# A graph network and a scanned block on one core: the first layer's sum moved into the stage that makes the count strips

**Profile.** One profiled execution on the slowest core, in us unless ns is written; L12 is line 12 of the kernel. 1 busy time (PEld: TensorE's weight loads), 2 busy tenths in 40 slices (PEclk: granted clock), 3 DMA queues, 4 the chain that ended last, 5 costly groups with the idle time before them and its releaser, 6 DMA issues. The chain is left out here.

```text
span 4082.3 us, 74221 instructions
## 1 busy us (share of the span) xinstructions
PE 3757.9 (92%) x21504; PEld 2515.2 (62%) x21505; DVE 2399.4 (59%) x7167; ACT 1635.4 (40%) x2438; POOL 1959.7 (48%) x1738
## 2 busy tenths in 40 slices
PE   0378877799999999999999998999999999999999
PEld 0245545444444444444444446888888888888888
DVE  3699999422222222222455556777777777777776
ACT  0266666311111111111000005666666666666665
POOL 1466676211111111111232336777777777777776
PEclk8699999899999999999999998999999999999999
DMA  6144444433333333332545442000000000000001
GB/s 140 51 130 136 139 130 145 164 137 142 142 131 121 142 142 141 130 138 107 188 176 183 169 147 69 0 0 0 0 0 0 0 0 0 0 0 0 0 0 63
DMA packets 189523, 357.62 MB, mean 88 GB/s; under 512 B 122515, under 2 KB 164229, under 8 KB 164384
## 3 DMA queue, kind: packets, MB, share of 16 engines
q1 hardware_dynamic: 150458, 261.73, 19.4%
q10 hardware_dynamic: 26118, 93.89, 5.9%
q0 software_dynamic: 12896, 1.38, 0.7%
HBM read 261.99 MB, written 94.93 MB: 87 GB/s over the span
## 5 line engine op out<-in xcount | busy, mean ns | idle before, releaser
L1538 PE MATMUL h_ps<-w_scan,zt 128*128 128x256 f32 x5880 | 1409.8, 380 | 0.0
L1538 PEld LDWEIGHTS h_ps<-w_scan,zt 128*128 128x128 f32 x5880 | 1055.8, 191 | 106.8
L1168 PE MATMUL acc<-h_split,strips 128*128 128x512 f16 x4802 | 1048.3, 380 | 20.3 <-DMA strips<-count_tab 19.1
L1469 DVE SCALAR_TENSOR_TENSOR state<-h_ps,zrs,b_up 128x256 f32 (+1 forms) x1421 | 620.6, 472 | 392.8 <-PE h_ps L1538 392.7
L1504 POOL TENSOR_TENSOR h<-h,state 128x1792 f32<-128x1792 f32 x210 | 837.7, 3989 | 2.5 <-ACT h L1435 2.5
L1168 PEld LDWEIGHTS acc<-h_split,strips 128*128 128x128 f16 x4802 | 470.1, 98 | 585.7 <-DMA strips<-count_tab 13.6
L1230 ACT ACTIVATE low<-acc 128x256 f32<-128x256 f32 x147 | 56.3, 383 | 1482.6 <-PE acc L1168 1482.6
L588 PE MATMUL win_ps<-hot_key,hot_src 128*128 128x294 f16 x2156 | 383.9, 313 | 167.8 <-DVE hot_key L559 135.2
L1168 PE MATMUL acc<-state,strips 128*128 128x512 f16 x2401 | 528.0, 380 | 6.9 <-DMA strips<-count_tab 5.7
L1448 ACT ACTIVATE z<-h 128x1792 f32<-128x1792 f32 x210 | 356.7, 1698 | 413.8 <-POOL h L1504 413.8
L1299 DVE TENSOR_TENSOR total<-acc,low 128x256 f32<-128x256 f32 x147 | 62.4, 424 | 771.2 <-POOL low L1352 771.2
(11 more groups left out here) (147 smaller groups left out, 2400.8 us busy)
## 6 DMA issues: line engine op xcount, KB each, us to landing
strips<-count_tab SPq DMA_DIRECT2D x147, 1568.0 KB, 6.5
count_tab<-strip ACTq DMA_DIRECT2D x49, 1568.0 KB, 5.4
ev<-key_tab SPq DMA_DIRECT2D x686, 2.0 KB, 1.7
ev<-key_tab POOLq DMA_DIRECT2D x392, 2.0 KB, 1.9
resid_tab<-yb ACTq DMA_DIRECT2D x49, 128.0 KB, 6.6
resid<-resid_tab SPq DMA_DIRECT2D x1, 6272.0 KB, 22.4
state<-in_x_dram SPq DMA_DIRECT2D x1, 6144.0 KB
x_in<-in_x_dram ACTq DMA_DIRECT2D x48, 128.0 KB, 6.9
```

The costliest lines, as they stand in the source:

```text
L1168: last = nc.tensor.matmul(acc[r][:, :], strips[:, r, s * P:(s + 1) * P], h_ab[i % 2][:, s, :], start=s == 0, stop=s == T - 1)
L1469: last = v.scalar_tensor_tensor(scan_h[:, bass.ds((sh % G) * TS + i, 1), :].rearrange("p a d -> p (a d)"), h_ps[j][:, a * D:(a + 1) * D], ...
L1538: last = nc.tensor.matmul(h_ps[j][:, a * D:(a + 1) * D], zt[:, u, 4 * j + 2 * a + c, :], w_scan[:, c, :], start=c == 0, stop=c == KC - 1)
```

**Timings so far.**

| what | value |
|---|---|
| time, median of three runs | 4080.22 us |
| the profiled execution's own time / its span | 4084.16 / 4082.3 us |
| TensorE busy | 3757.9 us (92%) |
| VectorE busy | 2399.4 us (59%) |
| ScalarE busy | 1635.4 us (40%) |
| GpSimd busy | 1959.7 us (48%) |
| layer matmuls (L1168), both groups | 1048.3 + 528.0 us |
| window matmuls (L588), 2156 | 383.9 us |
| first instruction of the scan's chain of waits | at 2471.52 us |

**Computes.**

```python
# x: (6250, 256) f32; src, dst: 200000 edges, sorted by dst
row = concat([src, loop]); col = concat([dst, loop])      # loop: 0..6249, one edge of a node to itself
deg = segment_sum(ones, col); dinv = rsqrt(deg)
norm = dinv[row] * dinv[col]
g = layernorm(x)
for i in range(3):                                        # graph layers
    h = g @ W[i]
    h = segment_sum(h[row] * norm[:, None], col) + b[i]
    g = relu(layernorm(h) * gamma[i] + beta[i])
x = x + g
y = layernorm(x)
for _ in range(30):                                       # the scan
    y = y + 0.01 * tanh(y); y = y * sigmoid(y)
    y = layernorm(y, ln_w, ln_b) @ fW.T + fb
return x + y
```

**Patch.** Set-up: the destination table in HBM holds each row three times, shifted by one row each, so that one gather brings 3 rows of 128 edges for a window. VectorE counts the six nodes' degrees of each of the 11 columns of windows in them. x is loaded into a buffer of its own in seven pieces, TensorE transposes and multiplies its 49 tiles by weights with their mean taken off, and ScalarE copies the raw products. The set-up's two blocks and the small one after them become one.

Strips: GpSimd adds the identity to the strip's diagonal block (the loop edges) before the strip is stored and used. Once the first strip is made, h of all tiles is scaled and split. While the strip of tile k is made, TensorE sums the first layer for tile k-1 from the strip in SBUF, in shares after window groups 2 to 10, and the products of the second layer's h for earlier tiles are made too. The separate degree matmuls go, and the number of edges is summed by ScalarE's copies themselves. Layers 2 and 3 are as before, without GpSimd's two additions for the loop edges. Another path, for inputs whose edges do not fit the windows, isn't taken with these inputs.

```diff
+        dst_tab = dram("dst_tab", [CH, 3, P], F32)
...
+                    sp.dma_start(dst_tab[:, 0, :].rearrange("(b p) e -> p b e", p=P), dst_f[:, :, :]).then_inc(dst_stored, 16)
+                    for c in range(1, 3):
+                        sp.dma_start(dst_tab[0:P - c, c, :], dst_f[c:P, 0, :]).then_inc(dst_stored, 16)
+                        sp.dma_start(dst_tab[P - c:CH - c, c, :].rearrange("(b p) e -> p b e", p=P),
+                                     dst_f[:, 1:CB, :]).then_inc(dst_stored, 16)
...
+                    for c in range(XC):
+                        full = min((c + 1) * TS, T - 1)
+                        act.dma_start(xs[:, c * TS:full, :],
+                                      x[c * TS * P:full * P, :].rearrange("(t p) d -> p t d", p=P)).then_inc(x_loaded[c], 16)
...
+                    def raw_out(t):
+                        act.wait_ge(prod, t + 1)
+                        nc.scalar.activation(state[:, t, :], h_ps[:, 0:D], ACT.Copy).then_inc(raw_made, 1)
+                    for t in range(T):
+                        act.wait_ge(x_turned, t + 1)
+                        if t >= 2:
+                            act.wait_ge(prod, t - 1)
+                        nc.scalar.activation(xt[:, t % 2, :, :].rearrange("p c n -> p (c n)"), xt_ps[:, 0:D],
+                                             ACT.Copy).then_inc(xt_copied, 1)
+                        if t >= 1:
...
+                    def turn(t):
+                        if t % TS == 0:
+                            c = t // TS
+                            pe.wait_ge(x_loaded[c], 32 if c == XC - 1 else 16)
+                        if t >= 1:
+                            pe.wait_ge(xt_copied, t)
+                        for c in range(KC):
+                            last = nc.tensor.transpose(xt_ps[:, c * P:(c + 1) * P], xs[:, t, c * P:(c + 1) * P], ident[:, :])
+                        last.then_inc(x_turned, 1)
+
+                    def multiply(t):
+                        if t == 0:
+                            pe.wait_ge(w0_made, KC)
+                        pe.wait_ge(xt_copied, t + 1)
+                        if t >= 1:
+                            pe.wait_ge(raw_made, t)
+                        for c in range(KC):
+                            last = nc.tensor.matmul(h_ps[:, 0:D], xt[:, t % 2, c, :], w0[:, c, :],
+                                                    start=c == 0, stop=c == KC - 1)
...
+                    for t in range(T):
+                        turn(t)
+                        if t >= 1:
+                            multiply(t - 1)
...
+                    nc.tensor.transpose(deg_ps, degs_n[:, 0:P], ident[0:T, 0:T]).then_inc(deg_turned, 1)
...
+                    SPLIT = 21
+                    for t in range(SPLIT):
+                        v.bn_stats(stats6[:, t, :], xs[:, t, :])
...
+                    for g in range(WG):
+                        if g >= 2:
+                            dve.wait_ge(near, (g - 1) * (WIN + 1))
+                        v.tensor_scalar(rel[:, g % 2, :], got_row(g), thr[:, g:g + 1], 1000.0, ALU.subtract, ALU.min).then_inc(near, 1)
+                        dve.wait_ge(near, g * (WIN + 1) + 1)
+                        for d in range(WIN):
+                            if d >= 1 or g >= 1:
+                                dve.wait_ge(near, g * (WIN + 1) + 1 + d)
+                            v.tensor_scalar(hit[:, :], rel[:, g % 2, :], float(d), None, ALU.is_equal, ALU.add,
+                                            accum_out=degs_w[:, g, d:d + 1]).then_inc(near, 1)
+
...
+        FIRST = 2
+
+        shares = [0] * FIRST + [T // (NG - FIRST) + (1 if j < T % (NG - FIRST) else 0) for j in range(NG - FIRST)]
...
+                            own = strip[:, u, bass.ds(t, 1), :].rearrange("p a d -> p (a d)")
+                            g.tensor_tensor(own, own, ident_h[:, :], ALU.add).then_inc(loops_added, 1)
+                            if late(t, 1):
+                                pool.wait_ge(counts_kept, t + 1)
+                            g.tensor_tensor(counts_sum[:, :], counts_sum[:, :], counts[:, u, :], ALU.add).then_inc(counts_kept, 1)
...
+                    def sum_out(t):
+
+                        dve.wait_ge(low_out, t + 1)
+                        if late(t, 1):
+                            dve.wait_ge(xr_made, t)
+                        v.tensor_tensor(total[:, :], acc_of(t)[:, 0:D], low[:, :], ALU.add).then_inc(both, 1)
+                        dve.wait_ge(both, t + 1)
+                        v.scalar_tensor_tensor(total[:, :], total[:, :], scale_down[:, 0, bass.ds(t, 1)],
+                                               rows3[:, 0, 0, :], ALU.mult, ALU.add).then_inc(biased, 1)
+                        dve.wait_ge(biased, t + 1)
+                        dve.sem_inc(seen, 1)
+                        v.bn_stats(row(stats6, t), total[:, :]).then_inc(stat_ch, 1)
+                        statistics(dve, tiny, t * 6, t)
...
+                                if g == 2 and is_tile(t) and late(k, 3):
+                                    sum_out(t)
...
+                            for s in range(T):
+                                dve.wait_ge(hi_made, s + 1)
+                                v.scalar_tensor_tensor(h_split[:, s, D:2 * D], state[:, s, :], scale_x[:, s:s + 1],
+                                                       h_split[:, s, 0:D], ALU.mult, ALU.subtract).then_inc(lo_made, 1)
...
+                            v.tensor_scalar(xr[:, :], total[:, :], mean(t), rstd[:, bass.ds(t, 1)],
+                                            ALU.subtract, ALU.mult).then_inc(xr_made, 1)
...
+                            if is_tile(t) and late(k, 1) and shares[g]:
+                                if done == 0:
+                                    pe.wait_ge(loops_added, t + 1)
+                                    if late(t, 2):
+                                        pe.wait_ge(both, t - 1)
+                                for s in range(done, done + shares[g]):
+                                    if isinstance(t, int) and t == 0:
+                                        pe.wait_ge(lo_made, s + 1)
+                                    last = nc.tensor.matmul(acc[1 - u][:, :], strip[:, 1 - u, s, :], h_split[:, s, :],
+                                                            start=s == 0, stop=s == T - 1)
+                                done += shares[g]
+                                if done == T:
+                                    last.then_inc(strip_done, 1)
+                            t = k - 4
+                            if g == 3 and is_tile(t):
+                                pe.wait_ge(xt_copied, T + t + 1)
+                                if late(t, 1):
+                                    pe.wait_ge(lo_made, T + t)
+                                for c in range(KC):
+                                    last = nc.tensor.matmul(h_ps[:, 0:D], xt[:, c, :], w_gnn[:, 1, c, :],
+                                                            start=c == 0, stop=c == KC - 1)
+                                last.then_inc(prod, 1)
+                            t = k - 3
+                            if g == 4 and is_tile(t):
+                                pe.wait_ge(xr_made, t + 1)
+                                if late(t, 1):
+                                    pe.wait_ge(xt_copied, T + t)
+                                for c in range(KC):
+                                    last = nc.tensor.transpose(xt_ps[:, c * P:(c + 1) * P], xr[:, c * P:(c + 1) * P], ident[:, :])
+                                last.then_inc(x_turned, 1)
...
+                    def other(k, u, g):
+                        t = k - 2
+                        if g == 1 and is_tile(t):
+                            act.wait_ge(strip_done, t + 1)
+                            if late(t, 1):
+                                act.wait_ge(both, t)
+                            nc.scalar.activation(low[:, :], acc[u][:, D:2 * D], ACT.Copy).then_inc(low_out, 1)
+                        if g == 3 and is_tile(k - 1) and late(k, 1):
+                            store(k - 1, 1 - u)
+                        t = k - 3
+                        if g == 5 and is_tile(t):
+                            act.wait_ge(x_turned, T + t + 1)
+                            if late(t, 1):
+                                act.wait_ge(prod, T + t)
+                            for c in range(KC):
+                                last = nc.scalar.activation(xt[:, c, :], xt_ps[:, c * P:(c + 1) * P],
+                                                            ACT.Relu, scale=cols2[:, 0, 0, c:c + 1], bias=cols2[:, 0, 1, c:c + 1])
+                            last.then_inc(xt_copied, 1)
+                        t = k - 4
+                        if g == 6 and is_tile(t):
+                            act.wait_ge(prod, T + t + 1)
+                            nc.scalar.activation(row(h_ab[1], t)[:, 0:D], h_ps[:, 0:D], ACT.Copy,
```

(149 more changed lines are left out.)

596 lines of the change are left out of this document (274 added, 322 removed).

**Predicted.** TensorE was to bound the strips at 18.1 us a tile; 157 + 42 + 887 + 24 = 1110 us starts the second layer 240 us earlier, the rest unchanged. Predicted 3842 us, between 3790 and 3910 us.

**After the run.** The kernel now needs 6.3% less time.

The changed kernel takes 3825.88 us, median of four runs (3823.69 to 3827.15), where the kernel before takes 4080.99 us in four runs. The ratio is 0.9373, with a 95% interval of 0.9357 to 0.9389. The profiled execution took 3824.65 us, with a span of 3823.0 us; the difference of the two spans is 259.3 us.

What follows compares the result with a forecast made beforehand.

Steps and rivals of the forecast that it cites:

- Which engine bounds what: Strips and first layer: VectorE sets 12.3 us a tile, TensorE 11.6 us; laid together, TensorE becomes the limit at 18.1 us.
- The way to a slower kernel: Strips: with single buffers each tile's chain through four engines runs in series, 24.5 us a tile, about 4150 us; slower 0.04.
- The window matmuls when packed: Strips on TensorE: about 0.13 us each when packed, 5.9 us a tile, from 0.69 us for four.
- The waits left: Strips on TensorE: 0.6 us a tile added for waits on ScalarE's copy and on the diagonal.
- The tiles in sum: Strips with the first layer between them: 887 us for 49 tiles at 18.1 us each.
- Filling, draining, reloading: Both ends of the overlapped stage: filling the pipeline about 42 us, draining and reloading strips about 24 us.
- The degrees' 77 passes: Set-up on VectorE: 77 passes over 384 elements, some 0.6 us each, near 45 us.
- The set-up, the term mis-sized: Before the strips: merged blocks gain, degrees cost near 45 us; the first one-hot is expected again near 157 us.
- the 240 us: Start of the second layer: near 1110 us instead of near 1350 us, 240 us earlier; later stages keep their times.

**Why the prediction was right.**

The main cause of the measured outcome is the overlap: the first layer's sum runs in gaps of TensorE while the strips are made. With the first layer run afterwards, and all other parts of the change kept, the kernel took 4094.7 us, against 3825.9 us with the overlap and 4080 us before. The mechanism was forecast as it came. Of the terms, the set-up's was mis-sized by two errors that partly cancel, and that the first one-hots came within 8 us of the forecast is in part luck.

- **Which engine bounds what.** The prediction said that VectorE sets the strips' pace (12.3 us a tile) and TensorE the first layer's (11.6 us), and that together TensorE becomes the limit at 18.1 us. Measured are 17.96 us a tile with TensorE busy for 98% of the stretch. The way to a slower kernel, a serial chain of hand-overs at 24.5 us a tile, did not come about: TensorE waits 0.32 us in a tile, and with half of the sum's columns left out a tile fell to 14.65 us. There VectorE was the limit, which the prediction had put at about 15 us.
- **The window matmuls when packed.** They were taken as 0.13 us each from 0.69 us for four, with the last one's way through the array taken off, and not as their busy time in the kernel before, 383.9 us for 2156 or 0.178 us each. They ran at 0.135 us. By busy time a tile would have been forecast about 2 us too long.
- **The waits left.** 0.6 us a tile was allowed, 0.32 us was found, for one copy of ScalarE. It could have been more: with the sum in one piece behind the windows a tile took 19.96 us and the kernel 3917.2 us.
- **The tiles in sum.** 887 us were forecast for them and 873.5 us measured. The rate made 7 us of the difference (49 * 0.14). The rest is the last tile's sum, which has no windows beside it and took 11.8 us instead of 17.96.
- **Filling, draining, reloading.** 42 and 24 us were forecast; 40.6 and 25.7 us were measured. The degrees' 77 passes on VectorE, put at 45 us, took 43.9 us (82.9 to 126.8 us).
- **The set-up, the term mis-sized.** The first one-hots were expected at 157 us and came at 165.2 us. The prediction let the merged blocks' gain and the degrees' cost cancel, and it overlooked a wait: the change moves the stores of two tables of 1664 single values each to the end of the set-up, where the last one's 21.8 us to landing hold up the next block. With these stores and that of the source table issued early the first one-hots came at 145.0 us and the kernel took 3805.2 us. So the work of the set-up gained 12 us that were not forecast, and the overlooked wait lost 20. In the three kernels with the layer run afterwards, with the sum in one piece and with half of its columns, the set-up is the same and the first one-hots came at 160.4 to 161.5 us, so the late stores cost between 15 and 20 us in an execution.
- **Where the 16 us between 3842 and 3825.9 us went.** 3842 is what the span before, 4082.3 us, gives less the 240 us. In spans the kernel gained 259.3 us, 19.3 more. The second layer began at 1105.0 us instead of 1110 (5.0 us), and it had begun at 1356.7 us before and not near 1350 (6.7 us): the first layer's 11.6 us a tile were right, but TensorE waited 5.70 us for strips at the change of layers, which the sum left out. The other 7.6 us came after that point, where the prediction had no change: 4.1 in the second layer, 0.9 in the third and 2.6 in the scan. In the kernel before, the last products of the first layer (1368.46 to 1372.04 us) lay behind the first 46 matmuls of the second layer's sum; now they lie in the draining, which accounts for 3.6 of the 4.1 us. The scan (1610.8 us before, 1608.2 in the changed kernel, 1608.2 to 1608.3 in the four experiments) remains unexplained. The median lies 2.9 us above the profiled span, which leaves 16.

The other parts of the change brought nothing by themselves. With them alone the kernel took 15 us more than before, in one run; that is about what the late stores cost, and the layer run afterwards with the stores early was not tried. There a tile of strips took about 12.0 us, hardly less than before, though the degree matmuls and first products were gone from it: VectorE waited 35.1 us for edges in a stretch of 400 us (18.3 us in the kernel before), and ScalarE 29.9 us for the diagonal that GpSimd adds (none before). Which of these waits brought about the other was not tried. The one-hots of the second tile came 27.7 us later than before (196.17 against 168.51 us), 3.0 of them from the set-up and 24.6 from the splitting of h between the first tile and the second.

**What to carry to other kernels.**

Two stages with different limits can be laid over each other, and the time of the pair is then the sum of work on the engine that they share, if no other engine needs longer: 17.96 us a tile here instead of 12.3 + 11.6, with the next engine at 14.65. Take that sum from starts of back-to-back runs, not from busy time or mean durations, and place the heavy matmuls between groups that wait for a copy; with the sum in one piece a tile took 19.96 us. When stores move, look at which block's end waits for them: stores of tables that this path never reads cost 15 to 20 us.

**What the runs showed of the hardware.**

- Two stores of 1664 values of 4 bytes, 6.5 KB each, issued 1.1 us apart, took 14.9 and 21.8 us from issue to landing, and that of the source table, 832 KB in rows of 512 bytes, issued just before them, 4.4 us. The second one's 21.8 us include the time that it shared with the first. Issued early, beside the set-up's other transfers, they took 17.2 and 20.9 us, where nothing waited for them. The Trainium skill, "DMA: Bandwidth & Descriptors", section "Rules for kernel authors", says that a last dimension that isn't contiguous becomes one descriptor per element. The trace agrees: 3598 packets under 512 bytes stand in the stretch from 100 to 155 us, and the two tables have 3328 values.
- The sum's matmuls of 512 columns started 0.215 us apart at a granted clock of 1.00, between window matmuls of another shape. The Trainium skill, "TensorE: Matmul & The Clock Gate", section "Wait — 56ns, not 53.3ns?", states 215.7 ns for 512 columns back to back on the full clock; the trace agrees.
- The granted clock differed between kernels in the strips. From 400 to 500 us its mean was 1.00 where TensorE was busy for 98.11 us, and 0.83 where the same window matmuls ran alone with gaps (busy for 68.48 us), that is, part of that stretch ran at 1.2 GHz. In that kernel none of VectorE's waits from 300 to 700 us was for TensorE, and VectorE was busy for 89.13 of the 100 us, so no effect of the lower level on the pace is seen there.
- An accumulated sum on ScalarE's copy of 588 columns adds a read of 0.19 us behind it. Two copies in a row took 1.21 us in the kernel before, so the second began 0.55 us after the first (1.21 - 0.66); with the reads it begins 0.65 us after it (601.36 - 600.71 us in the changed kernel). The read costs about 0.10 us a copy.
